# Splitting the node products into bf16 parts inside their own PSUM banks, with step 0 moved ahead of chunk 1

### What does this kernel compute?

```python
edge_in = jnp.concatenate([h[row], h[col], dist], axis=1)
e = silu(edge_in @ eW1 + eb1)
e = silu(e @ eW2 + eb2)
agg = segment_sum(e, row, num_segments=3125)
out = silu(jnp.concatenate([h, agg], axis=1) @ nW1 + nb1) @ nW2 + nb2
return layernorm(x + out)
```

### Which lines change?

Each pair of windows keeps its PSUM bank until all three parts of P are out. Once ScalarE has copied part 0, one product with minus the identity subtracts it in the same bank (`less`), ScalarE copies part 1, and so again for part 2, beside the P and Q products of the next pairs. `p_part`, which formed P afresh for parts 1 and 2, is gone. The table products of chunk 1 come behind step 0 on TensorE. GpSimd waits ahead of groups 1, 2 and 3 for certain products of TensorE. The payload of chunk 0 is copied to PSUM ahead of its sort, as that of the other chunks was, and ScalarE makes the payloads of chunk 0 earlier and those of the rest later. Numbers of semaphore counts follow.

```diff
@@ -187,17 +187,23 @@
 PAIRS = [(b, min(b + 2, WIN)) for b in range(0, WIN, 2)]
 PAIR_SPANS = [(a, min(a + 4, len(PAIRS))) for a in range(0, len(PAIRS), 4)]
 
-PARTS = [(s, b, min(b + 4, WIN)) for s in range(1, SPLITS) for b in range(0, WIN, 4)]
 USE_PQ = len(PAIR_SPANS)
-USE_PARTS = USE_PQ + len(PAIRS)
-USES = USE_PARTS + len(PARTS)
-
...
+PQ_SLOTS = len(PAIRS) + SPLITS - 1
+
+
+def slot_uses():
+
+    uses, n = {}, USE_PQ
+    for i in range(PQ_SLOTS):
+        for s in range(SPLITS):
+            if 0 <= i - s < len(PAIRS):
+                uses[i - s, s] = n
+                n += 1
+    return uses, n
+
+
+PART_USE, USES = slot_uses()
+WC_SLOT = PQ_SLOTS - SPLITS - 2
...
@@ -518,37 +524,31 @@
                 A.activation(xT[0:r, q0:q1, :],
                              work_ps[n % 4][0:r, 0:(q1 - q0) * LO].rearrange("p (b l) -> p b l", b=q1 - q0),
                              ACT.Copy).then_inc(work_read, 1)
-            for q, (b0, b1) in enumerate(PAIRS):
+            def copy_pair(q, s):
+                b0, b1 = PAIRS[q]
                 n = b1 - b0
-                act.wait_ge(work_ready, USE_PQ + q + 1)
+                act.wait_ge(work_ready, PART_USE[q, s] + 1)
                 both = work_ps[(USE_PQ + q) % 4][0:LO, 0:2 * n * HID].rearrange("p (q b f) -> p q b f", q=2, b=n)
-                A.activation(p_table[0:LO, b0:b1, 0, :], both[:, 0], ACT.Copy)
-                A.activation(q_sb[:, b0:b1, :], both[:, 1], ACT.Copy).then_inc(work_read, 1)
-                if q == 2:
+                last = A.activation(p_table[0:LO, b0:b1, s, :], both[:, 0], ACT.Copy)
+                if s == 0:
+                    last = A.activation(q_sb[:, b0:b1, :], both[:, 1], ACT.Copy)
+                last.then_inc(work_read, 1)
+
+            for i in range(PQ_SLOTS):
+                for s in range(SPLITS):
+                    if 0 <= i - s < len(PAIRS):
+                        copy_pair(i - s, s)
+                if i == 2:
                     act.wait_ge(w_landed, 32)
-                    load_twice(0, 0, ECOL)
-                if q == 6:
+                    load_twice(0, *CODED[0])
+                if i == 4:
                     load_coded(0)
-
...
+                if i >= WC_SLOT and i - WC_SLOT < SPLITS:
+                    act.wait_ge(wc_ps_ready, i - WC_SLOT + 1)
+                    A.activation(wc_part[:, i - WC_SLOT, :], turn_ps[0:SPLITS, 0:HID], ACT.Copy).then_inc(wc_copied, 1)
             clear(agg[1])
-            for i in range(2, len(PARTS)):
-                copy_part(i)
-                if i == 4:
-                    split_weights(0)
-                if i == 9:
-                    load_coded(1)
+            load_twice(0, COL0[1], ECOL)
+            split_weights(0)
...
@@ -628,6 +628,7 @@
             place_weights(1)
             turned(1)
             place_weights(2)
+            load_coded(1)
             for m in range(GROUPS):
                 if m > TIGHT:
                     silu2(m - 1)
@@ -718,6 +719,13 @@
             for g in range(GROUPS):
                 if g == 0 or chunk_of(g) != chunk_of(g - 1):
                     pool.wait_ge(index_ready, chunk_of(g) + 1)
+                if g == 1:
+                    pool.wait_ge(window_ready, 1)
+                if g == 2:
+                    pool.wait_ge(offsets_ready, 2)
+                if g == 3:
+                    pool.wait_ge(step_ready, 1)
+                    pool.wait_ge(window_ready, 2)
                 if g >= RING:
                     pool.wait_ge(*first_done(g - RING))
                 for j in range(GT):
@@ -783,50 +791,43 @@
                 last.then_inc(work_ready, 1)
...
+            def pq(q):
+                b0, b1 = PAIRS[q]
                 n = b1 - b0
-                pe.wait_ge(work_read, max(q // 4, USE_PQ + q - 4) + 1)
+                pe.wait_ge(work_read, (PART_USE[q - 4, SPLITS - 1] if q >= 4 else q) + 1)
                 mm(work_ps[(USE_PQ + q) % 4][0:LO, 0:2 * n * HID].rearrange("p (q b f) -> p q b f", q=2, b=n),
-                   xT[0:n * NF, q, :], w1_sb[0:n * NF, :, 0:n, :], True, True).then_inc(work_ready, 1)
-                if q == 0:
-                    pe.wait_ge(consts_ready, 1)
-                    pe.wait_ge(fills_ready, FILLS)
-                    part(OFFSET, 0, 0)
-
...
+                   xT[0:n * NF, q, :], w1_sb[0:n * NF, :, 0:n, :], True, False, skip_group_check=True).then_inc(work_ready, 1)
+
+            def less(q, s):
+
+                b0, b1 = PAIRS[q]
+                pe.wait_ge(work_read, PART_USE[q, s - 1] + 1)
+                mm(work_ps[(USE_PQ + q) % 4][0:LO, 0:(b1 - b0) * HID], minus_b[0:LO, 0:LO], p_table[0:LO, b0:b1, s - 1, :],
+                   False, s == SPLITS - 1, skip_group_check=True).then_inc(work_ready, 1)
+
+            def row_split(s):
+                pe.wait_ge(wc_copied, s) if s else pe.wait_ge(wc_row_in, 16)
                 last = mm(turn_ps[0:SPLITS, 0:HID], ones[0:1, 0:SPLITS], wc_row[:], True, s == 0)
                 for t in range(s):
                     last = mm(turn_ps[0:SPLITS, 0:HID], minus_b[0:SPLITS, 0:SPLITS], wc_part[:, t, :], False, t == s - 1)
                 last.then_inc(wc_ps_ready, 1)
-                sort(0, s)
-            for i in range(SPLITS, len(batches(0))):
+
+            for i in range(PQ_SLOTS):
+                if i < len(PAIRS):
+                    pq(i)
+                for s in range(1, SPLITS):
+                    if 0 <= i - s < len(PAIRS):
+                        less(i - s, s)
+                if i == 0:
+                    pe.wait_ge(consts_ready, 1)
+                    pe.wait_ge(fills_ready, FILLS)
+                    part(OFFSET, 0, 0)
+                if i >= WC_SLOT and i - WC_SLOT < SPLITS:
+                    row_split(i - WC_SLOT)
+                if i >= WC_SLOT:
+                    sort(0, i - WC_SLOT)
+            for i in range(PQ_SLOTS - WC_SLOT, len(batches(0))):
                 sort(0, i)
-                if i in (3, 5, 7):
-                    p_parts(1)
 
...
@@ -844,6 +845,7 @@
             def first_layer(m):
                 if m == 0 or chunk_of(m) != chunk_of(m - 1):
                     pe.wait_ge(w_split, chunk_of(m) + 1)
+                    pe.wait_ge(window_read, chunk_of(m) + 1)
                 windows = nc.values_load_multi_w_load_instructions(
                     p_at[0:1, GT * m:GT * m + GT], engines=(ENG.PE,), min_val=0, max_val=(WIN - 1) * SPLITS * HID,
                     skip_runtime_bounds_check_because="a window's number is a count of 24 comparisons")[1]
@@ -922,17 +924,8 @@
                     last = mm(y_banks[i][0:LO, (b - b0) * NF:(b - b0 + 1) * NF], h, n2_sb[:], True, True)
                 last.then_inc(y_ready, 1)
 
-            p_parts(1)
             part(DEST, 0, 0)
-            p_parts(1)
             part(WINDOW, 0, 0)
-            p_parts(2)
-            part(OFFSET, 1, 0)
-            p_parts(1)
-            part(DEST, 1, 0)
-            p_parts(1)
-            part(WINDOW, 1, 0)
-            p_parts(3)
             pe.wait_ge(work_read, USES)
             pe.wait_ge(wc_in, 16)
             pe.wait_ge(w2_in, 32)
@@ -952,6 +945,10 @@
                     last = segment(m - 4)
                 if m <= TIGHT:
                     last.then_inc(step_ready, 1)
+                if m == 0:
+                    part(OFFSET, 1, 0)
+                    part(DEST, 1, 0)
+                    part(WINDOW, 1, 0)
                 for name, k, i in TENSOR.get(m, ()):
                     if name != CARRY:
                         part(name, k, i)
@@ -1189,14 +1186,11 @@
                     else:
                         dve.wait_ge(step_ready, SORT_STEP[n - SORTS] + 2)
                 if i == 0:
-                    dve.wait_ge(load_ready, 1 + (V - 1) * (min(k, 2) + 1))
+                    dve.wait_ge(load_ready, V + 1 + (V - 1) * min(k, 2) if k else V)
                     if k:
                         dve.wait_ge(hots_ready, sum(HOTS[:n]))
-                        then(D.tensor_copy(load_c(LOAD[k]), load[:, c0:c0 + LOAD[k], :, :].rearrange("p c v e -> p (c v e)").bitcast(F32)))
-                if k:
-                    values = load_c(LOAD[k])[:, V * a:V * (a + m)].bitcast(BF16).rearrange("p (m v e) -> p m v e", m=m, v=V)
-                else:
-                    values = load[:, c0:c0 + m, :, :]
+                    then(D.tensor_copy(load_c(LOAD[k]), load[:, COL0[k]:COL0[k + 1] if k + 1 < CHUNKS else ECOL, :, :].rearrange("p c v e -> p (c v e)").bitcast(F32)))
+                values = load_c(LOAD[k])[:, V * a:V * (a + m)].bitcast(BF16).rearrange("p (m v e) -> p m v e", m=m, v=V)
```

More of the change, by code:

```diff
@@ L440, in _ @@
             for n0, n1 in ((0, 7), (7, len(PAIRS))):
-                sp.wait_ge(work_read, USE_PQ + n1)
+                sp.wait_ge(work_read, PART_USE[n1 - 1, 0] + 1)
                 b0, b1 = PAIRS[n0][0], PAIRS[n1 - 1][1]
@@ L528, in _ @@
+            for i in range(PQ_SLOTS):
[3 more added lines that the diff above has]
+                if i == 2:
```

(18 more changed lines are left out.)

### What did one profiled run look like?

How to read it: one execution, slowest core, us unless ns; L and a number is a source line. 1 busy time by engine, 2 the same in 40 slices (tenths; PEclk the granted TensorE clock), 3 DMA queues, 4 the chain that set the end, 5 groups by cost and what they waited for, 6 DMA issues and landing times.

```text
span 624.1 us, 15236 instructions
## 1 busy us (share of the span) xinstructions
PE 537.7 (86%) x4700; PEld 455.6 (73%) x4700; DVE 464.3 (74%) x1364; ACT 355.4 (57%) x798; POOL 433.5 (69%) x465
## 2 busy tenths in 40 slices
PE   4977969879979979998999899889987888879893
PEld 3444768768867868886988788768776777768683
DVE  6988799988999898989898988986543442234346
ACT  4632665354645555756666575555466555557554
POOL 2437776776777777777777777777777777777741
PEclk9997898789999998999999999999999999999997
DMA  5301111111111111111111121111111111111111
GB/s 122 105 18 54 52 53 52 47 57 51 46 49 57 53 53 55 54 55 48 56 54 55 48 58 52 52 56 52 57 52 56 52 57 52 57 52 55 54 36 51
DMA packets 17216, 34.19 MB, mean 55 GB/s; under 512 B 8133, under 2 KB 9477, under 8 KB 17142
## 3 DMA queue, kind: packets, MB, share of 16 engines
q0 software_dynamic: 14080, 28.86, 15.7%
q1 hardware_dynamic: 2620, 3.43, 2.1%
q10 hardware_dynamic: 442, 0.93, 0.6%
HBM read 30.73 MB, written 2.40 MB: 53 GB/s over the span
## 4 chain that ended last, share of the span: by engine, by line
DVE 29%; PE 28%; POOL 24%; issue 14%; DMA 2%; DVEq 2%; ACT 0%; SPq 0%; ACTq 0%; POOLq 0%
POOL q_rows L724 24%; PE layer_ps L737 12%; PE sort_ps L737 8%; PE seg_ps L737 7%; DVE agg L1285 3%; DVE load_hot L1214 3%; DVE count L1057 2%; DVE hot L1270 2%; DVE place L1101 2%; DVE col_hot L1208 1%; DMA q_rows<-q_table,q_index 1%; DVE row_hot L1209 1%; PE turn_ps L836 1%; DVEq L1277 1%; DMA src_i<-in_src_dram 1%
## 5 line engine op out<-in xcount | busy, mean ns | idle before, releaser
L724 POOL DMA_INDIRECT q_rows<-q_table,q_index x440 | 421.4, 958 | 148.6 <-issue 129.6
L583 ACT ACTIVATE e<-layer_ps 128x512 f32<-128x512 f32 x110 | 65.7, 597 | 204.4 <-PE seg_ps L737 200.1
L1285 DVE TENSOR_TENSOR agg<-agg,seg_ps 128x125 f32 x416 | 93.3, 280 | 87.2 <-PE seg_ps L737 84.5
L737 PE MATMUL layer_ps<-hotT,p_table 128*128 128x128 bf16 x1320 | 153.1, 223 | 0.2
L737 PE MATMUL layer_ps<-ident_f,q_rows 128*128 128x128 f32 x440 | 125.3, 285 | 27.2 <-DMA q_rows<-q_table,q_index 26.7
L737 PE MATMUL seg_ps<-hot,e 128*128 128x125 f32 x880 | 125.6, 287 | 26.6 <-DVE agg L1285 26.3
L737 PEld LDWEIGHTS layer_ps<-hotT,p_table 128*128 x1320 | 120.3, 98 | 18.9 <-issue 1.5
L737 PEld LDWEIGHTS seg_ps<-hot,e 128*128 128x128 f32 x880 | 109.7, 196 | 30.6 <-issue 28.6
L737 PE MATMUL layer_ps<-w_sb,h 128*128 128x128 f32 x880 | 120.2, 280 | 0.0
L737 PEld LDWEIGHTS layer_ps<-w_sb,h 128*128 128x128 f32 x880 | 112.1, 194 | 4.8 <-issue 0.4
L737 PEld LDWEIGHTS layer_ps<-ident_f,q_rows 128*128 128x128 f32 x440 | 62.8, 143 | 36.2 <-DMA q_rows<-q_table,q_index 34.6
(11 more groups left out here) (196 smaller groups left out, 465.5 us busy)
## 6 DMA issues: line engine op xcount, KB each, us to landing
q_rows<-q_table,q_index POOLq DMA_INDIRECT x440, 2.5
q_table<-q_in_sb SPq DMA_DIRECT2D x1, 784.0 KB
x_sb<-in_x_dram ACTq DMA_DIRECT2D x1, 700.0 KB
q_table<-q_in_sb SPq DMA_DIRECT2D x1, 616.0 KB
out_dram<-x_sb SPq DMA_DIRECT2D x1, 364.0 KB
out_dram<-x_sb SPq DMA_DIRECT2D x1, 224.0 KB
w_in<-in_edge_weight_dram SPq DMA_DIRECT2D x1, 185.9 KB
dst_i<-in_dst_dram SPq DMA_DIRECT2D x1, 185.9 KB
```

The source lines that it names most:

```text
L583: A.activation(e2[:, m % 2, :], e_of(m)[:], ACT.Silu).then_inc(e2_ready, 1)
L724: P.indirect_dma_start(q_rows[:, g % RING, j, :], None, q_table, bass.IndirectOffsetOnAxis(ap=q_index[:, GT * g + j:GT * g + j + 1], axis= ...
L737: return nc.tensor.matmul(o, lhsT, rhs, start=start, stop=stop, **kw)
L1285: D.tensor_tensor(o, o, seg_ps[:, j * LO:(j + 1) * LO], ALU.add).then_inc(agg_added, 1)
```

### How long did it take before?

| | |
|---|---|
| time, median of 3 runs | 623.69 us (621.83 to 625.85) |
| the profiled execution | 625.97 us, its span 624.1 us |
| mean granted TensorE clock | 0.966 of full speed |
| TensorE matmuls busy | 537.7 us (86%) |
| VectorE busy | 464.3 us (74%) |
| GpSimd busy | 433.5 us (69%) |
| ScalarE busy | 355.4 us (57%) |
| chain that ended last | VectorE 29%, TensorE 28%, GpSimd 24%, issue 14% |

### What was predicted before the run?

GpSimd's gathers bound it: first gather's start, 551 us, some 9 us lost and a tail of about 23 us. Earlier start, later OFFSET, the 2.15 us regained and new waits sum to a 0.5 us gain: 623.0 us, between 619.0 and 626.0.

### Faster or slower?

The edit hardly moved the run time (+0.24%).

The kernel after takes 624.69 us (median of 42 runs, 623.13 to 626.88), the kernel before 623.62 us (median of 42, 621.10 to 625.85): 1.07 us more. The ratio of the runs is 1.0024, with a 95% interval of 1.0016 to 1.0032, so it is slower by a quarter of a per cent (1.5 us by this ratio), inside the 1% either way. The span of the profiled execution went from 624.1 to 624.8 us. These two executions took 625.97 us, more than any of the 42 runs of before, and 626.62 us.

The account below looks back on a forecast made before the run.

Parts of the forecast that it names:

- The bound: GpSimd's 440 gathers, one per 1.25 us, take about 551 us; only an earlier start plus some 9 us can be won.
- That OFFSET would come late: TensorE's opening: OFFSET of chunk 1, behind step 0 and group 0's gathers, at about 49.5 us, some 2 us later.
- That VectorE would be late by it: VectorE's work on chunk 1: some 1.5 to 2 us later because of OFFSET.
- That little of what TensorE is freed from reaches the gathers: Whole kernel: the sum is a gain of only 0.5 us.
- within 1%: Whole kernel: time within 1% of before, chance 0.84; faster by over 1% 0.11, slower by over 1% 0.05.
- The step that failed: Chunk 1's sort: VectorE gets back its 2.15 us wait for TensorE, so chunk 1's index comes within 0.7 us.
- The prediction's own warning: Step 0 late or at the lower clock, chunk 1's index 3 us later, all shifts: 627 us; no chance of its own.
- The second term that failed: End of chunk 0's sort: without the part product that held it 1.08 us, first gather about 1.5 us earlier.
- GpSimd's new waits: Ahead of groups 2 and 3: cost about 1 us, inside the slack that the earlier start makes.

Follow-up runs that it names:

- the first four experiments: Kernel after with OFFSET ahead of step 0 (622.26 us), without GpSimd's new waits (624.62), with chunk 0's sort from slot 9 (624.71), and unchanged (624.93).

### Why was the prediction wrong?

**The cause.** The change made the kernel slower because OFFSET, a pair of small products that VectorE needs before it can place chunk 1's edges, was issued behind step 0, and step 0 waits for group 0's gathers to land. VectorE then stood idle for 3.60 us (0.68 before) at a point where it is the engine that sets the pace, and chunk 1's index, on which GpSimd's gathers from group 6 on depend, came late; so did chunk 2's, which VectorE works out next and on which those from group 13 on depend. Two runs show it from both sides. With OFFSET alone moved back ahead of step 0, the kernel after fell from 624.93 to 622.26 us on the same chip, 2.67 us, and from slower to slightly faster than before (622.82 us there, ratio 0.998, interval 0.9966 to 0.9995). In its trace chunk 1's index came 2.7 us sooner behind chunk 0's; group 6 was issued 1.24 to 1.28 us sooner behind the first gather, and the rest shows at group 13, 1.5 and 2.8 us sooner behind group 6 than in the two traces of the kernel after. With OFFSET alone delayed in the kernel before, by 2.13 us, the time was 625.80 us against 623.99, a ratio of 1.0034 (1.0018 to 1.0049).

**What was right.** The bound: 440 gathers, one every 1.25 us, whose busy time and issue time hardly moved (421.4 and 129.6 us before, 421.8 and 130.2 after). That OFFSET would come late: forecast at 49.5 us, it ran at 50.10. That VectorE would be late by it: 2.83 us by the first traces, where 1.5 to 2 were forecast. That little of what TensorE is freed from reaches the gathers. The time of 624.69 us lies in the range of 619 to 626 us, and within 1% had 84%.

**The step that failed** is the one that said that VectorE "gets 2.15 us back, its wait for TensorE at 66.9", so that chunk 1's index would come within 0.7 us of where it was and the sum would be a gain of 0.5 us: 2.15 us back less 1.5 to 2 us of delay. Without the 2.15 us the same sum is a loss of 1.5 to 2 us, and the measured ratio of 1.0024 is a loss of 1.5 us. By the two profiled executions alone the index did come only 0.70 us later (72.69 against 71.99 us); that was the luck of which execution was profiled. The step read one execution as the kernel, one that at 625.97 us was slower than all 42 timed runs of it. In that execution TensorE's granted clock was 0.51 from 55 to 60 us, its lower level (1.2 of 2.4 GHz), four part products took 2.07 us, and TensorE was late for chunk 1's sort. In a second execution of the same kernel the clock there was 0.95, the same products took 1.13 us, VectorE did not wait at all, and chunk 1's index came 29.70 us behind chunk 0's instead of 31.94. After the change it came 32.72 and 32.76 us behind in two executions. So nothing is given back where the clock holds, and chunk 1's index is 3.0 us late; where it drops as in that execution, 0.8 us. The kernel before with OFFSET 2.13 us late shows both sides: VectorE had no such wait, and chunk 1's index came 0.15 us sooner than in the execution with the drop, but 2.09 us later than in the one without.

How often each kind of execution occurs is open. The 42 times of before do fall in two heaps, 16 at or below 622.56 us and 26 at or above 623.03, 1.85 us apart by their medians. In the 35 runs of the kernel before that stood beside the first four experiments there is the same gap, and the mean granted clock is 0.974 in the 18 below it and 0.970 in the 17 above it. That the heaps are the two kinds of execution is argued, not shown: the two that were profiled took 625.97 us, above both heaps, and 623.01 us, the lower edge of the upper one.

The clock agrees with what the Trainium skill says in "TensorE: Matmul & The Clock Gate", "Part 1: The HAM clock gate": it is one of two levels and falls when the engine goes idle. In the kernel after, TensorE was busy 0.34 of the 5 us from 55 to 60, and the clock was 0.50 there and from 60 to 65. It did not matter there: through chunk 1's sort VectorE waited for TensorE only 0.98 us ahead of the index, as in every trace. What TensorE did before the drop does not tell the two executions of the kernel before apart: it was busy 3.14 and 3.32 of the 5 us from 45 and from 50 us where the clock fell to 0.51, and 3.48 and 3.01 where it held. Why it fell in one alone stays open.

The prediction's own warning named chunk 1's index 3 us late, from a late step 0. That is the delay measured where the clock held, but it was priced at 627 us, 3.3 us above before, and the median rose by 1.07 us.

**The second term that failed** is the first gather 1.5 us earlier. It started at 41.06 us against 41.14. The part product that held up the end of chunk 0's sort was gone, but the pairs now take four copies of ScalarE each and stand ahead of the sort on TensorE; VectorE waited 0.48 and 0.44 us for sort batches, and copied chunk 0's payload first (0.37 us). In a second execution the first products took 1.13 us instead of 1.92, VectorE had neither wait, and from the first conversion of src to the first index it took 31.11 us instead of 32.61: there the 1.5 us did come. In three of four traces with this opening it took 32.5 to 32.6 us. The kernel before took 32.63 and 32.67 us in both of its traces.

**GpSimd's new waits** were not the main cause. They held groups 2 and 3 back by 0.08 and 1.01 us, but group 6 waits for chunk 1's index behind them. Without the waits group 6 came 32.05 us behind the first gather instead of 32.11, and the time was 624.62 us beside 624.93 (ratio to before 1.0013, interval 0.9998 to 1.0028), so by the times alone a part of the loss (0.3 us by the medians, 0.9 us by the two ratios) is not excluded.

**The rest of the change is a small gain.** With OFFSET back in its place, what is left of the change is the ratio of 0.998. So the account is about 2.7 us lost by the order and about 1.2 us won by the rest (0.2% of 623; by the interval 0.3 to 2.1 us, and 0.56 us by the medians), which leaves the 1.5 us of the ratio 1.0024. Which part wins it was not taken apart. One piece is seen in the traces: with chunk 0's payload in PSUM, VectorE's instruction that builds the one-hot loads (`load_hot`), beside which GpSimd does its arithmetic, took 1.07 us in all full batches, where one of them had taken 1.70 and another 1.22 with the payload in SBUF, and GpSimd's first conversion beside it took 0.50 instead of 1.21. Before and after:

```profile
30.72 1.70 DVE L1214 TENSOR_TENSOR load_hot<-col_hot,load 125x1776 bf16<-125x1776 bf16 x1
```

```profile
31.84 1.07 DVE L1208 TENSOR_TENSOR load_hot<-col_hot,const_ps 125x1776 bf16<-125x1776 bf16 x1
```

The Trainium skill's page "SBUF — State Buffer", "Who interferes with whom", has the rule: a VectorE instruction with two SBUF inputs contends with a GpSimd instruction that reads SBUF. The trace agrees: only before the change, with both inputs in SBUF, do the longer durations stand in it.

**How far a single trace goes.** Behind group 22, the first of chunk 3, all eight traces take 442.5 to 443.9 us to the last gather, so what OFFSET's place costs has shown itself by then. From the first gather to group 22 it took 116.1 and 113.0 us in the two traces of the kernel before, 116.1 and 117.8 in those of the kernel after, 114.2 with OFFSET ahead of step 0, and 116.8 in the kernel before with OFFSET late. The first trace of each kernel has the same 116.1, and group 22 stood at 157.16 us against 157.26 before: this pair alone could not have told the sign of the change. Still open is what makes the rest of the differences between executions; TensorE's granted clock dips at different moments of each.

### What carries over to other kernels?

When an engine that sets the pace needs a small product from another engine, the place of that product in the other engine's order can be worth more than microseconds of saved work there: ask what the instruction ahead of it waits for. Don't book a wait that the profile shows as slack until a second execution shows it too, and check the granted clock of that stretch first. For differences of a few tenths of a per cent, compare distances between events of the same execution, not times from its start.

### What was not expected of the hardware?

- The granted clock of one stretch differs between executions of the same kernel: 0.51 and 0.95 from 55 to 60 us, and chunk 1's index came 2.24 us later where it was 0.51. The spans of the two executions are 2.9 us apart (624.1 and 621.2), other dips included.
- In the opening the granted clock reads 1.00 in the records of both executions of the kernel after, although the same two products took 1.92 us in one and 1.13 us in the other. There the durations tell more than the record.
- The first gather of one kernel started at 41.06 us in one execution and 38.86 us in another, and the spans (624.8 and 623.7) differ by only half of that: GpSimd's wait ahead of group 13 grew from 2.16 to 3.41 us.
